# Head attention behind the last row units: the mask of every second tile added by VectorE, scores over five banks

## What was changed

From step 25 on (`LATE`, the first step without row units ahead), the second and fourth tile of a step lose their mask product on TensorE; VectorE adds the mask to the score on its way from the bank to `work`, and ScalarE takes the exponential in place there. The late tiles go round five banks (4, 5, 6, 2, 3), and the late slots all use bank 0. TensorE waits before the first late tile until every earlier slot is emptied. In a late step VectorE serves the step's first slot, then adds the two masks, then serves the other slots.

```diff
--- before.py
+++ after.py
@@ -195,7 +195,7 @@
                  "hs_ready hnat_ready hi_ready lo_ready agg_ready aggT_ready hn_ready r_ready "
                  "n_ready z_ready rT_ready zT_ready wT_ready t_ready nT_ready h_ready back_ready xs_saved "
                  "first_psum firstk_ready firstq_ready proj_ready part1_ready part2_ready part3_ready less_ready maxpart_ready maxrow_ready rowmax_done "
-                 "slot_ready slot_free v_psum v_ready score_ready prob_ready pv_done pair_saved "
+                 "slot_ready slot_free v_psum v_ready score_ready masked_ready prob_ready pv_done pair_saved "
                  "wh_psum wh_ready f2_ready f1_psum f1_ready fcol_saved alone_ready alone_saved "
                  "small less_one top_ready top_psum toprow_ready key_link keyparts_ready keys_psum keyrow_ready gscore_ready arg_ready gprob_ready "
                  "gpv_step gout_ready elu_out result_ready mask_in gfold_ready").split()
@@ -241,10 +241,24 @@
         step_uses = uses_by_step()
         tail_uses = [("pick", BLOCKS - 1), ("turn_ctx", 1), ("project", 1)]
 
+        LATE = next(g for g in range(HEAD_STEPS) if all(u[0] != "row" for s in step_uses[g:] for u in s))
+        added = [4 * g + j for g in range(LATE, HEAD_STEPS) for j in (1, 3)]
+        added_at = {n: i for i, n in enumerate(added)}
+
+        def tile_bank(n):
+
+
+            return 4 + n % 3 if n < 4 * LATE else (4, 5, 6, 2, 3)[n % 5]
+
+        def tile_before(n):
+
+            return next((m for m in range(n - 1, -1, -1) if tile_bank(m) == tile_bank(n)), None)
+
         all_uses = lead_uses + sum(step_uses, []) + tail_uses
         slot_order = [u for u in all_uses if u[0] != "scale"]
 
         slot_at = {u: n for n, u in enumerate(slot_order)}
+        first_late = slot_at[next(u for s in step_uses[LATE:] for u in s if u[0] != "scale")]
         TAIL_BANKS = dict(zip(tail_uses, (0, 7, 6)))
 
         def slot_bank(n):
@@ -252,7 +266,7 @@
 
             if slot_order[n] in TAIL_BANKS:
                 return TAIL_BANKS[slot_order[n]]
-            return 2 * (n % 2)
+            return 2 * (n % 2) if n < first_late else 0
 
         block = ctx.enter_context(nc.Block())
 
@@ -620,11 +634,21 @@
                 for col, top in h_cols:
                     v.tensor_scalar(col, top, NO_EDGE / 2, NO_EDGE, ALU.is_lt, ALU.mult).then_inc(S["alone_ready"], 1)
 
-            for use in all_uses:
+            def add_mask(n):
+
+
+                g, j = divmod(n, 4)
+                dve.wait_ge(S["score_ready"], n + 1)
+                dve.wait_ge(S["pv_done"], (n - PROBS) // 4 + 1)
+                v.tensor_tensor(work[:, n % PROBS, :], psum[:, tile_bank(n), :],
+                                noedge_t[:, 2 * (g % BLOCK_STEPS) + j // 2, halves[g // BLOCK_STEPS // PAIRS]], ALU.add
+                                ).then_inc(S["masked_ready"], 1)
+
+            def serve(use):
                 if use[0] == "scale":
                     for _ in later_norm:
                         pass
-                    continue
+                    return
                 empty(use)
                 if use[0] == "row" and use[2] == UNITS - 1:
                     cut_maxima(use[1])
@@ -632,6 +656,21 @@
                         find_alone()
                 if use == ("max", 2):
                     link(v.tensor_tensor(xs[:, :, :], xs[:, :, :], bo_s[:, None, :].to_broadcast([P, T, D]), ALU.add))
+
+            for use in lead_uses:
+                serve(use)
+            for g in range(HEAD_STEPS):
+                early = [u for u in step_uses[g] if u[0] != "scale"][:1]
+                for use in early:
+                    serve(use)
+                for n in range(4 * g, 4 * g + 4):
+                    if n in added_at:
+                        add_mask(n)
+                for use in step_uses[g]:
+                    if use not in early:
+                        serve(use)
+            for use in tail_uses:
+                serve(use)
 
             normalise(1, summed=True)
             for k in range(2):
@@ -830,7 +869,11 @@
                 act.wait_ge(S["score_ready"], n + 1)
                 if n >= PROBS:
                     act.wait_ge(S["pv_done"], (n - PROBS) // 4 + 1)
-                a.activation(work[:, n % PROBS, :], psum[:, 4 + n % 3, :], ACT.Exp, scale=HD ** -0.5).then_inc(S["prob_ready"], 1)
+                source = psum[:, tile_bank(n), :]
+                if n in added_at:
+                    act.wait_ge(S["masked_ready"], added_at[n] + 1)
+                    source = work[:, n % PROBS, :]
+                a.activation(work[:, n % PROBS, :], source, ACT.Exp, scale=HD ** -0.5).then_inc(S["prob_ready"], 1)
                 if n >= TILES and n % TILES == 3:
                     save_context(n // TILES - 1)
             save_context(BLOCKS - 1)
@@ -1104,11 +1147,17 @@
                 c = halves[b // PAIRS]
                 for j in js:
                     n, kt, head = 4 * g + j, 2 * s + j // 2, b % PAIRS * 2 + j % 2
-                    if n >= 3:
-                        pe.wait_ge(S["prob_ready"], n - 2)
-                    mm(psum[:, 4 + n % 3, :], identb_s[:], noedge_t[:, kt, c], start=True, stop=False)
-                    mm(psum[:, 4 + n % 3, :], k_rows[0:ROWS + PARTS, head, kt * P:(kt + 1) * P],
-                       q_rows[0:ROWS + PARTS, head, c], start=False, stop=True).then_inc(S["score_ready"], 1)
+                    bank, before = tile_bank(n), tile_before(n)
+                    if before in added_at:
+                        pe.wait_ge(S["masked_ready"], added_at[before] + 1)
+                    elif before is not None:
+                        pe.wait_ge(S["prob_ready"], before + 1)
+                    if n == 4 * LATE:
+                        pe.wait_ge(S["slot_free"], first_late)
+                    if n not in added_at:
+                        mm(psum[:, bank, :], identb_s[:], noedge_t[:, kt, c], start=True, stop=False)
+                    mm(psum[:, bank, :], k_rows[0:ROWS + PARTS, head, kt * P:(kt + 1) * P],
+                       q_rows[0:ROWS + PARTS, head, c], start=(n in added_at), stop=True).then_inc(S["score_ready"], 1)
 
             def context(g):
 
```

## The program it belongs to

```python
def _L1_gnn_ref(node_features, adjacency_matrix, Wq, Wk, Wv, Wo, bo):
    q, k, v = ...                    # b, 8 heads, 1024 nodes, 16
    scores = jnp.einsum('bhqd,bhkd->bhqk', q, k) / jnp.sqrt(jnp.float32(d))
    mask = adjacency_matrix[:, None, :, :] > 0
    scores = jnp.where(mask, scores, jnp.float32(-1000000000.0))
    w = jax.nn.softmax(scores, axis=-1)
    ctx = jnp.einsum('bhqk,bhkd->bhqd', w, v)
    ctx = ctx.transpose(0, 2, 1, 3).reshape(b, n, h * d)
    return ctx @ Wo + bo
```

## The kernel as it stood

| | |
|---|---|
| time, median of 3 (lowest to highest) | 337.23 us (317.39 to 337.88) |
| the profiled execution: time, span of its slowest core | 317.39 us, 315.6 us |
| PE busy | 295.3 us (94%) |
| DVE busy | 204.4 us (65%) |
| ACT busy | 146.3 us (46%) |
| chain that ended last | PE 76%, DVE 9%, DMA 5%, ACT 4% |
| head attention, step 0 to the last context | about 103.4 to 229 us of the span |
| steps 25 to 31 | 205.6 to 229 us |

### Its profile

The page is one execution under the profiler, slowest core; times in us unless marked ns, Lnnn a source line. Parts: engine busy times, 40 slices in busy tenths (PEclk is TensorE's granted clock), DMA queues, the critical chain, the costliest instruction groups (busy, mean ns, idle before and its releaser), DMA issues.

```text
span 315.6 us, 4353 instructions; the slowest of 8 cores (313.1 to 315.6 us)
## 1 busy us (share of the span) xinstructions
PE 295.3 (94%) x1529; PEld 139.3 (44%) x1529; DVE 204.4 (65%) x469; ACT 146.3 (46%) x270; POOL 69.0 (22%) x65
## 2 busy tenths in 40 slices
PE   8978999998998999999999999999998799988994
PEld 3433344445324333434343443432354378653784
DVE  4876517348574789876767689720046988859882
ACT  1406326153545546465656555567622446315450
POOL 2004999993035600000000003000003000120000
PEclk9999999999999899999999999999999999999998
DMA  6999700000024501101010100000000000000000
GB/s 156 311 308 329 241 0 0 0 3 0 7 62 93 116 2 25 28 0 28 0 28 1 28 0 3 0 1 2 1 3 0 0 2 0 0 2 1 0 35 33
DMA packets 6934, 14.59 MB, mean 46 GB/s; under 512 B 1920, under 2 KB 3584, under 8 KB 6912
## 3 DMA queue, kind: packets, MB, share of 16 engines
q1 hardware_dynamic: 6144, 12.73, 13.5%
q0 software_dynamic: 768, 1.57, 2.3%
HBM read 10.58 MB, written 0.52 MB: 35 GB/s over the span
## 4 chain that ended last, share of the span: by engine, by line
PE 76%; DVE 9%; DMA 5%; ACT 4%; issue 2%; SPq 2%; POOL 0%; DVEq 0%
PE banks L1123 9%; PE banks L1109 9%; PE banks L1302 9%; PE banks L1110 9%; PE banks L1047 8%; DMA k_rows<-in_adj 5%; PE banks L953 4%; DVE junk L642 3%; PE banks L1033 2%; PE banks L1058 2%; PE banks L907 2%; PE banks L1201 2%; PE banks L963 2%; PE banks L1270 2%; PE banks L1266 2%
## 5 line engine op out<-in xcount | busy, mean ns | idle before, releaser
L561 DVE CUSTOM_DVE_ANT_0 junk<-banks,noedge 128x1024 bf16<-128x1024 f32 x64 | 77.5, 1223 | 24.9 <-PE banks L1047 19.8
L833 ACT ACTIVATE work<-banks 128x512 f32<-128x512 f32 x128 | 69.3, 595 | 46.7 <-PE banks L1110 46.6
L1109 PE MATMUL banks<-noedge_t,identb_s 128*128 128x512 bf16 x128 | 49.3, 385 | 0.0
L1110 PE MATMUL banks<-q_rows,k_rows 99*128 99x512 bf16 x128 | 49.1, 384 | 0.0
L335 POOL TENSOR_TENSOR rstd<-var,minus_half 128x4 f32<-128x4 f32 x8 | 8.2, 1030 | 165.6 <-DVE var L455 165.6
L1302 PEld LDWEIGHTS banks<-wh,work 128*128 128x128 f32 x256 | 31.7, 191 | 5.9 <-ACT work L888 2.1
L1123 PE MATMUL banks<-work,vp 128*32 128x512 f32 x256 | 34.0, 604 | 0.0
L1302 PE MATMUL banks<-wh,work 128*128 128x129 f32 x256 | 33.2, 278 | 0.4
L1047 PE MATMUL banks<-k_rows,q_rows 96*128 96x512 bf16 x112 | 33.2, 380 | 0.4 <-DVE rowmax L561 0.3
L888 ACT ACTIVATE work<-work 128x512 f32<-128x512 f32 x32 | 19.9, 629 | 19.7 <-DVE work L670 16.5
L670 DVE SCALAR_TENSOR_TENSOR work<-qp,fcol,banks 128x512 f32<-128x512 f32 x32 | 23.1, 743 | 5.2 <-PE banks L1270 4.9
(11 more groups left out here) (163 smaller groups left out, 389.6 us busy)
## 6 DMA issues: line engine op xcount, KB each, us to landing
stage<-in_adj SPq DMA_DIRECT2D x4, 512.0 KB, 10.9
k_rows<-in_adj SPq DMA_DIRECT2D x4, 512.0 KB, 13.6
stage<-in_adj_t SPq DMA_DIRECT2D x4, 512.0 KB, 13.2
k_rows<-in_adj_t SPq DMA_DIRECT2D x4, 512.0 KB, 13.3
q_rows<-qp SPq DMA_DIRECT2D x48, 32.0 KB, 2.0
k_rows<-kp POOLq DMA_DIRECT2D x24, 64.0 KB, 2.9
late_s<-in_late_pack SPq DMA_DIRECT2D x1, 600.0 KB, 16.1
gru_s<-in_gru_pack SPq DMA_DIRECT2D x1, 579.0 KB, 7.3
```

Of the source, the lines that this page charges most:

```text
L561: v.tensor_tensor_reduce(junk[:, n % 2, :], two_banks(bank), noedge[:, t, :], 1.0, LOWEST, ALU.add, ALU.max, rowmax[:, b, at:at + 1]).then ...
L833: a.activation(work[:, n % PROBS, :], psum[:, 4 + n % 3, :], ACT.Exp, scale=HD ** -0.5).then_inc(S["prob_ready"], 1)
L1109: mm(psum[:, 4 + n % 3, :], identb_s[:], noedge_t[:, kt, c], start=True, stop=False)
L1110: mm(psum[:, 4 + n % 3, :], k_rows[0:ROWS + PARTS, head, kt * P:(kt + 1) * P], q_rows[0:ROWS + PARTS, head, c], start=False, stop=True).th ...
```

## Forecast, written ahead of the run

TensorE was taken to bound the last seven steps of the head attention. The terms, -3.0 + 0.4 + 0.8 + 0.3 = -1.5 us, on the profiled execution's 317.4 us gave 315.9 us, range 313.9 to 317.6 us.

## On the chip

New time over old: 0.9967, so close to no change.

The ratio of the times, changed kernel to kernel before, is 0.9967, 95% interval 0.9951 to 0.9982: about 1.05 us faster (0.6 to 1.6 us) among comparable executions, whose medians are 317.3 us before and 316.2 us changed. The median of all 33 executions of the changed kernel is 334.67 us (314.79 to 337.81), that of all 35 of the kernel before 336.37 us. About half the executions of either kernel lie some 20 us above the rest, with a lower granted clock on some cores; the medians fall among those, the profiled executions do not, and the ratio compares only the others. The profiled execution of the changed kernel took 314.79 us.

The account below looks back on a forecast made before the run.

Parts of the forecast that it names:

- The work removed: Last seven steps of the head attention: 14 of 28 mask products leave TensorE, 14 x 0.215 = 3.0 us saved.
- the wait at the entry: At the first late score: it now waits for the last row unit, ending at 205.98 instead of going at 205.64, costing 0.4 us.
- What bounds the stretch: Last seven steps of the head attention: TensorE is the limit, busy all 19.7 us, so work it loses is worth time.
- The slot that VectorE serves first: Steps with a slot: VectorE serves it ahead of sums, ScalarE starts late and runs into the context save, about 0.3 us.
- The end: Last contexts: the last one waits for a sum and the exponentials queued behind it, about 0.8 us more.
- The way to the other side: Last seven steps: VectorE handovers idle ScalarE 0.7 us each step, 4.9 us against 3.0 removed, 319.3 us; no separate chance.

## Review

### Why the prediction was wrong in its figure and mostly right in its mechanism

The prediction gave 315.9 us with a range of 313.9 to 317.6 us. The measured median is 334.67 us, outside it. The step that failed is the base: the forecast saving was taken off the 317.39 us of the profiled execution, while the metric is a median over all executions, of which about half lie some 20 us higher. The three times given with the kernel before, 317.39, 337.23 and 337.88 us, already had their median there. The prediction did say that it spoke of executions like the profiled one; the median of those (16 of 33) is 316.2 us, 0.3 us above the figure. That it lies in the range says little, as no change at all, 317.4 us, would have done so too. The saving of 1.5 us lies inside what was measured, 0.6 to 1.6 us (ratio 0.9967, interval 0.9951 to 0.9982), at its upper end.

The terms of that saving say more. The stretch from the start of the context of step 23 to the end of the last context became 1.30 us shorter. The work removed was sized right, the wait at the entry was a wrong term, and the two other terms were too small. That 1.5 us were forecast to come back and 1.8 did is partly luck, since the entry was sized too large.

**What bounds the stretch: right.** It was said that TensorE sets the pace in the last seven steps of the head attention, so that its work is worth time. Five of the seven steps became 0.44 or 0.45 us shorter, with two products less in each. TensorE was busy 2.83 us less over the stretch.

**The work removed: right.** 3.0 us was forecast for 14 mask products. At the 0.445 us of an unhindered step it is 7 x 0.445 = 3.1 us. The lengths of a plain step, put at 2.7 us falling to 2.3, were read about 0.1 us too short (2.85 before, 2.40 changed); their difference was right.

**The main cause of the outcome.** The stretch became 1.30 us shorter (24.35 to 23.05 us), because 3.1 us of TensorE's work went and 1.8 us came back as waits: 0.2 in step 25, 0.5 in step 29, 1.1 before the last context. With every mask left on TensorE and the scores merely spread over five banks, the stretch took 24.50 us, so the gain is from the masks. With the masks moved but three banks kept it took 25.29 us, longer than before, so more banks are the condition for it: while ScalarE waits for a sum, TensorE has to have somewhere to go on.

**The entry wait: a wrong term.** 0.4 us was forecast for the first late score waiting until the last row unit is emptied. TensorE did idle 0.42 us there, but step 25 did not lose by it: with three banks and no wait at the entry it took the same 3.20 us. What step 25 lost, 0.22 us, was lost at the product that turns the maxima of the last row units, which starts 2.3 us after the last context before it, in that run as in the kernel before and in the changed kernel. The mask product taken away ahead of it only made TensorE wait longer for VectorE, whether at the entry or there: without the entry wait it stood idle there for 0.48 us, and in the kernel before for 0.26 us. The prediction had this wait at nothing. Where all masks stayed on TensorE, the entry wait made the step 0.15 us longer.

**The slot that VectorE serves first: right, too small.** 0.3 us was forecast for all steps with a slot, together with the save of the context. Step 29 alone lost 0.5 us: in step 28 ScalarE stood idle for 0.93 us, as the first sum came behind the slot of the lonely nodes, and it then saved late a context that the next one waits for. With the sums put ahead of the slot, nothing else changed, step 29 took 2.40 us instead of 2.91. The Trainium skill, "PSUM — Partial Sum Buffer", section "Engine vs sequencer instructions", says that VectorE's and ScalarE's queues are strict FIFO; the traces agree: the sum of step 30 whose score was ready at about 219.5 us started at 220.80, right behind the two instructions that empty a slot.

**The end: the term was too small, and its causes half seen.** 0.8 us was forecast for the last tile's sum and the queue of exponentials before it; it was 1.1 us. It was taken to belong to the last step alone. With the last step's masks back on TensorE 0.50 us of wait was left, held by a queue that a late start in step 30 had filled. With the sums ahead of the slots and the last step unchanged the wait was 0.95 us, now held by the sums of the last step. With both edits it was gone, and the stretch took 21.91 us. Either cause alone holds a wait, so neither can be sized alone.

**The way to the other side: the idle time came, the cost did not.** The rival was that every handover leaves ScalarE idle, 4.9 us in all, and lets it set the pace, 1.9 us slower in sum. In the changed kernel ScalarE did wait 4.8 us for sums, but in four waits, one in each step with a slot, and with five banks TensorE lost by them only in step 29 and at the end. With three banks the rival came about: ScalarE waited 6.7 us in total for sums, and the stretch was 0.94 us longer than before.

### What to carry to other kernels

Work moved from the limiting engine to an idle one pays at the full price of that work only in steps where the longer route is hidden; look for each place where a chain drains (a phase's end, an accumulator that is saved and started again) and keep the short route there. On an engine that serves in order, put the item that another engine's chain needs ahead of one that nobody waits for: here that alone was worth 0.55 us beside 3.1 us of work removed. Before a new wait is charged, look for a later wait in the same step that would have held the engine anyway: here it took up the whole of the entry wait. With the right order and the last step left as it was, the stretch took 21.91 us instead of 24.35, 2.44 us less and not 1.30. Give the longer route its buffers in the same change, and test each part alone: here each by itself made the stretch longer. And take a forecast off the same number that the result will be: a saving of 1 us taken off one execution says nothing of a median that lies 20 us above it.

### What the runs showed of the hardware

A sum of a bank and a bf16 mask, 128x512, took 0.678 to 0.692 us in the changed kernel. The Trainium skill, "VectorE: DVE Perf Modes", section "The TRN2 errata — SBUF-src ops pay a fixed extra latency per instruction", states 691 ns measured for an fp32 `tensor_tensor` add of 512 elements; the trace agrees, here with one input in a bank and the other bf16.

An exponential in place in `work` took 0.63 us against 0.59 us out of a bank, in the changed kernel:

```profile
L876 ACT ACTIVATE work<-banks 128x512 f32<-128x512 f32 x15 | 8.9, 594 | 0.4 <-PE banks L1159 0.4
L876 ACT ACTIVATE work<-work 128x512 f32<-128x512 f32 x14 | 8.8, 632 | 4.8 <-DVE work L643 4.8
```

Back to back the two kinds in turn start 0.52 and 0.48 us apart (at 223.60, 224.12 and 224.60 us), 0.50 in the mean. Four out of banks end after 2.07 us, so they start (2.07 - 0.59) / 3 = 0.49 us apart. The longer duration costs 0.01 us each in a queue; it counts in full only at the last one.
